# Latent attention and ternary layer on eight cores: a step's scores made ahead of the turned probabilities, and three changes to the last ternary tiles

### Which function is being tuned?

```python
x = x + tanh(g_xattn[0]) * causal_attention(layernorm(x), ctx, ctx)       # 16 heads
x = x + tanh(g_ffn[0])   * experts(layernorm(x))                          # 8 experts, top 2
x = x + tanh(g_xattn[1]) * latent_attention(ctx, layernorm(x), mask)      # third layer
x = x + tanh(g_ffn[1])   * ternary_ffn(layernorm(x))                      # fourth layer

def latent_attention(x, latents, mask, ...):   # 16 heads of 64, all in float32
    xn, ln = layernorm(x) * g + b, layernorm(latents) * g + b
    q  = rmsnorm(heads(ln @ Wq)) * scale
    kv = concatenate([xn @ Wkv, ln @ Wkv])     # 64 + 64 keys of a sequence
    k, v = rmsnorm(heads(kv[keys])), heads(kv[values])
    attn = softmax(where(mask, q @ k.T, -max))
    return (attn @ v) @ Wout + bout

def ternary_ffn(x, w_gate, w_up, w_down):      # 128 -> 512 -> 128
    # activations rounded to 8 bits by row, weights rounded to -1, 0, 1
    return bitlinear(silu(bitlinear(x, w_gate)) * bitlinear(x, w_up), w_down)
```

### What was edited?

The two blocks at the end of a step's TensorE program change places: the scores of group s-6 are made first, and then the probabilities of group s-8 are turned. For the last two tiles of the ternary layer the up product goes to a PSUM bank of its own (before, gate and up product of a tile shared one). For the last tile the two rounding instructions, `xr` and `xq`, are VectorE's instead of GpSimd's. Sizes, types and the number of instructions stay.

```diff
     def tensor_rest(pe, s):
-        if live(s, 8, G):
-            g, b = s - 8, s % 2
-            pe.wait_ge(probs_normed, g + 1)
-
-            pe.wait_ge(v_copied, min(g + 2, G))
-            for u in range(4):
-                mm = pe.transpose(ps_vp[:, u * P:(u + 1) * P], probs_n[:, b, u], c.ident[:])
-            mm.then_inc(probs_turned, 1)
         if live(s, 6, G):
...
             mm.then_inc(scores_done, 1)
+        if live(s, 8, G):
+            g, b = s - 8, s % 2
+            pe.wait_ge(probs_normed, g + 1)
+
+            pe.wait_ge(v_copied, min(g + 2, G))
+            for u in range(4):
+                mm = pe.transpose(ps_vp[:, u * P:(u + 1) * P], probs_n[:, b, u], c.ident[:])
+            mm.then_inc(probs_turned, 1)
...
-    def bank_of(t):
-        return banks[t == NT - 1]
+    def bank_of(t, lag=None):
+
+        return banks[2] if lag == UP and t >= NT - 2 else banks[t == NT - 1]
...
-            pool.tensor_scalar(xr[:, b], z[:, b, :], scale[:, b], ROUND, ALU.mult, ALU.add).then_inc(xr_done, 1)
+            if t < NT - 1:
+                pool.tensor_scalar(xr[:, b], z[:, b, :], scale[:, b], ROUND, ALU.mult, ALU.add).then_inc(xr_done, 1)
...
-            pool.wait_ge(xr_done, t + 1)
-            if t >= 2:
-                pool.wait_ge(x_turned, t - 1)
-            pool.tensor_scalar(xq[:, b], xr[:, b], ROUND, LEVELS, ALU.subtract, ALU.min).then_inc(xq_done, 1)
+            if t < NT - 1:
+                pool.wait_ge(xr_done, t + 1)
+                if t >= 2:
+                    pool.wait_ge(x_turned, t - 1)
+                pool.tensor_scalar(xq[:, b], xr[:, b], ROUND, LEVELS, ALU.subtract, ALU.min).then_inc(xq_done, 1)
...
+            if t == NT - 1:
+                dve.wait_ge(size_steps, 4 * (t + 1))
+                dve.wait_ge(xq_done, t)
+                dve.tensor_scalar(xr[:, b], z[:, b, :], scale[:, b], ROUND, ALU.mult, ALU.add).then_inc(xr_done, 1)
+                dve.wait_ge(xr_done, t + 1)
+                dve.wait_ge(x_turned, t - 1)
+                dve.tensor_scalar(xq[:, b], xr[:, b], ROUND, LEVELS, ALU.subtract, ALU.min).then_inc(xq_done, 1)
...
-        tern = ternary(Mem(nc, ctx, "ternary_"), banks[1], (banks[6], banks[0]), c, a, xres, perc, out)
+        tern = ternary(Mem(nc, ctx, "ternary_"), banks[1], (banks[6], banks[0], banks[1]), c, a, xres, perc, out)
```

More of the change, by code:

```diff
@@ L1588, in ternary @@
     for bank in banks:
-        of_bank = [use for use in USES if bank_of(use[1]) is bank]
+        of_bank = [(lag, t) for lag, t in USES if bank_of(t, lag) is bank]
         BEFORE.update(zip(of_bank[1:], of_bank))
@@ L1702, in tensor @@
             lag, t = use
-            ps = bank_of(t)
+            ps = bank_of(t, lag)
             if use in BEFORE:
@@ L1738, in vector @@
                 dve.wait_ge(hr_done, t - 1)
-            dve.scalar_tensor_tensor(hid[:, b], bank_of(t)[:], back[:, b, 2:3], swish[:], ALU.mult, ALU.mult).then_inc(hid_done, 1)
+            dve.scalar_tensor_tensor(hid[:, b], bank_of(t, UP)[:], back[:, b, 2:3], swish[:], ALU.mult, ALU.mult).then_inc(hid_done, 1)
         t = tile(s, NORM)
```

### What does the profiler show before the change?

How to read it: one execution, slowest core, us unless ns; L and a number is a source line. 1 busy time by engine, 2 the same in 40 slices (tenths; PEclk the granted TensorE clock), 3 DMA queues, 4 the chain that set the end, 5 groups by cost and what they waited for, 6 DMA issues and landing times.

```text
span 369.6 us, 9614 instructions; the slowest of 8 cores (367.1 to 369.6 us)
## 1 busy us (share of the span) xinstructions
PE 309.9 (84%) x3370; PEld 222.9 (60%) x3370; DVE 277.5 (75%) x698; ACT 246.7 (67%) x662; POOL 200.7 (54%) x237
## 2 busy tenths in 40 slices
PE   7879986217999998957889999999999999987873
PEld 3457765103777776524667677777877777765631
DVE  4567985796897777345587878889999997966663
ACT  2578986433756666034789897979989898886232
POOL 5697987134463410367747576786856575512130
PEclk9989999556999999996899999999999999999996
DMA  7613233575222351110000000000000000000000
GB/s 158 205 55 95 70 106 108 166 198 108 44 52 59 47 41 30 30 28 0 17 2 16 2 8 10 2 18 2 16 3 9 3 9 3 9 2 8 3 7 22
DMA packets 12514, 16.35 MB, mean 44 GB/s; under 512 B 1986, under 2 KB 9540, under 8 KB 12468
## 3 DMA queue, kind: packets, MB, share of 16 engines
q1 hardware_dynamic: 10004, 12.66, 11.9%
q0 software_dynamic: 1248, 2.56, 5.0%
q10 hardware_dynamic: 1216, 0.53, 0.5%
HBM read 13.19 MB, written 2.56 MB: 43 GB/s over the span
## 4 chain that ended last, share of the span: by engine, by line
PE 42%; DVE 20%; ACT 12%; issue 11%; POOL 5%; DMA 3%; ACTq 0%; DVEq 0%; POOLq 0%
ACT probs L1216 5%; PE bank L939 4%; PE bank L940 4%; PE bank L941 4%; DVE perceiver_square_sums L1293 4%; PE bank L1369 3%; DVE perceiver_qk_n L1285 3%; PE bank L967 3%; DVE perceiver_neg_peak L1256 2%; PE bank L1434 2%; PE bank L1480 2%; DMA experts_rows_blk<-z_out,row_of 2%; PE bank L1502 2%; PE bank L1423 2%; PE bank L1357 2%
## 5 line engine op out<-in xcount | busy, mean ns | idle before, releaser
L1172 POOL TENSOR_TENSOR perceiver_rnorm<-perceiver_square_sums,half_pow 128x8 f32<-128x8 f32 x48 | 81.6, 1708 | 18.8 <-DVE perceiver_square_sums L1293 18.5
L1216 ACT ACTIVATE probs<-bank,perceiver_neg_peak 128x128 f32<-128x128 f32 x128 | 45.2, 367 | 4.1 <-DVE perceiver_neg_peak L1256 3.9
L1293 DVE TENSOR_REDUCE perceiver_square_sums<-perceiver_squares 128x8 f32<-128x512 f32 x48 | 31.6, 681 | 16.8 <-ACT perceiver_squares L1183 16.7
L919 POOL DMA_INDIRECT experts_rows_blk<-z_out,row_of x23 | 22.9, 995 | 38.5 <-PE bank L949 25.1
L1357 PE MATMUL bank<-w_h,perceiver_z_h 128*128 128x256 bf16 (+1 forms) x144 | 42.0, 291 | 1.6 <-DVE oT L1264 1.3
L1359 PE MATMUL bank<-w_h,perceiver_z_l 128*128 128x256 bf16 (+1 forms) x144 | 41.8, 290 | 0.0
L1358 PE MATMUL bank<-w_l,perceiver_z_h 128*128 128x256 bf16 (+1 forms) x144 | 41.8, 290 | 0.0
L1285 DVE SCALAR_TENSOR_TENSOR perceiver_qk_n<-perceiver_rnorm,bank 128x512 f32<-128x512 f32 x48 | 32.1, 682 | 5.2 <-POOL perceiver_rnorm L1172 5.2
L1183 ACT ACTIVATE perceiver_squares<-bank 128x512 f32<-128x512 f32 x48 | 27.9, 619 | 3.7 <-PE bank L1359 3.4
L1151 POOL DMA_INDIRECT perceiver_expert_y<-sorted_y,slot x16 | 15.8, 985 | 25.3 <-DMA sorted_y<-experts_rows_blk 21.9
L1216 ACT ACTIVATION_READ_ACCUMULATOR probs<-bank,perceiver_neg_peak 128x1 f32 x128 | 26.3, 205 | 0.0
(11 more groups left out here) (268 smaller groups left out, 907.6 us busy)
## 6 DMA issues: line engine op xcount, KB each, us to landing
attention_raw<-split_w SPq DMA_DIRECT2D x16, 480.0 KB, 4.1
sorted_y<-experts_rows_blk SPq DMA_DIRECT2D x23, 64.0 KB
ternary_raw<-tern_w SPq DMA_DIRECT2D x1, 768.0 KB, 7.2
z_out<-z_rows SPq DMA_DIRECT2D x8, 64.0 KB, 1.9
perceiver_w_out<-perc_out SPq DMA_DIRECT2D x1, 512.0 KB
out<-xres SPq DMA_DIRECT2D x8, 64.0 KB, 1.6
experts_rows_blk<-z_out,row_of POOLq DMA_INDIRECT x23, 3.7
ctx_rows<-ctx ACTq DMA_DIRECT2D x1, 320.0 KB, 6.0
```

The costliest lines, as they stand in the source:

```text
L1172: pool.tensor_tensor(rnorm[:, b], square_sums[:, b], c.half_pow[:, 0:8], ALU.pow).then_inc(rnorm_done, 1)
L1216: act.activation(probs[:, b, u], scores[:, u // 2, u % 2, :], ACT.Exp, bias=neg_peak[:, b, u:u + 1], accum_out=sums[:, b, u:u + 1]).then_i ...
L1293: dve.reduce_sum(square_sums[:, b], squares[:, b].rearrange("p (h d) -> p h d", d=D1), AX.X).then_inc(reduced, 1)
```

### How fast was the old version?

| | |
|---|---|
| median of 3 runs | 373.02 us (370.98 to 388.96) |
| the profiled execution's own time | 371.45 us |
| its span, slowest core (all cores) | 369.6 us (367.1 to 369.6) |
| TensorE matmuls (PE), busy | 309.9 us (84%) |
| VectorE (DVE), busy | 277.5 us (75%) |
| ScalarE (ACT), busy | 246.7 us (67%) |
| GpSimd (POOL), busy | 200.7 us (54%) |
| chain that ended last | PE 42%, DVE 20%, ACT 12%, issue 11%, POOL 5%, DMA 3% |

### Faster or slower?

Slower: a run takes 2.1% more time than it did.

The changed kernel takes 380.08 us (median of 4 runs, 378.24 to 380.84) against 372.45 us for the kernel before (4 runs). The ratio is 1.0211, with a 95% interval of 1.0152 to 1.0270: 7.6 to 7.9 us slower.

What follows compares the result with a forecast made beforehand. The prediction took a tight loop chain through TensorE, ScalarE and VectorE, with some 0.1 to 0.2 us of slack, to bound the kernel. Its sum was 373 + 4.5 - 1 - 0.5 = 376 us, range 369.5 to 383.

Steps and rivals of the forecast that it cites:

- slower by over 2%: Whole kernel: the outcome of a time more than 2% above the kernel before, given a chance of 0.20.
- VectorE's peaks gain nothing from earlier scores: Attention loop, 205 to 330 us: VectorE's peaks waited for scores only once, 0.8 us, so earlier scores give little.
- the turned probabilities come later: Attention loop: they end about 0.6 us later; 0.3 us delay per step, on the path in about half of 30: +4.5 us.
- The slack: Loop chain of turned probabilities, ScalarE's copy, product and oT: tight, with some 0.1 to 0.2 us to spare.
- the filled wait for the copied values: TensorE in the loop: scores fill its wait for copied values, 1.5 us in all, giving back about 1 us.
- the tail gains 0.5 us: After the loop: rounding on VectorE and the up product's own bank shorten waits, counted as -0.5 us.

### Why was the prediction right in its direction and short in its size?

**The main cause.** Making a step's scores before the turned probabilities puts 0.6 us of score matmuls into the chain of turned probabilities, ScalarE's copy, product with the values and oT, VectorE's copy of that product out of PSUM. Counted from the last query or key product, the turned probabilities begin 0.71 us later in every second step (0.82 us instead of 0.11 us). Of this 0.40 us is absorbed, and the product starts 0.31 us later, 2.15 us instead of 1.84 us. VectorE, which takes its work in program order, waits for that product before all that follows in the step. With the order changed alone the kernel took 378.51 us, ratio 1.0191, against 1.0211 with the full change; with the old order and only the tail's changes it took 373.80 us, ratio 1.0036. With GpSimd's row fetches inside the loop left out, so that they disturb nothing, the attention loop (the first oT copy to the last) took 161.7 us in the new order and 157.0 us in the old one: 4.7 us. That a late product costs by itself was shown with the old order kept: a filler matmul of about 0.22 us ahead of the product lengthened the loop by 3.3 us, to 160.3 us, and the same filler behind it by 1.1 us, to 158.1 us.

**The forecast** was 376 us in a range of 369.5 to 383, slower by 3 us. The time is inside it and on the side that was forecast, but the loss is 7.6 us. It falls to "slower by over 2%", which had a chance of 0.20, though the interval of the ratio, 1.0152 to 1.0270, holds 2% too. Step by step:

- That VectorE's peaks gain nothing from earlier scores: this held. They had waited 0.8 us in all for scores, once between 205 and 330 us, and with the scores first this wait is gone from the list (core 6), so there was no more to gain.
- That the turned probabilities come later, with 0.3 us on the path in about half of some 30 steps, +4.5 us: this held, with 4.7 us measured and the product 0.31 us late. The way to it was in part luck. The slack was put at 0.1 to 0.2 us, and 0.40 us was absorbed. 3.6 us of the 4.7 us lie in the running steps; 1.1 us lie in the last five step intervals, where the attention drains (23.2 us instead of 22.1 us), and these the forecast did not look at. There TensorE has nothing left to turn beside the copy, and two of these intervals are each about 0.7 us longer.
- That the filled wait for the copied values gives back 1 us: this missed. The 4.7 us is the net cost with that wait filled, and nothing had to be taken off it; the forecast had also used the same wait once already, as 0.28 us, to come from 0.6 us to 0.3 us. TensorE's 1.5 us of waits for the copied values went, and 3.7 us of waits for the copied probabilities came on a core whose signals were not held up (core 6).
- That the tail gains 0.5 us: this missed. The rounding did become 0.75 us quicker, but VectorE's roundings delayed the swish of the tile before by 0.63 us. The last up product stands behind filler matmuls as feared: the last hidden product waited 1.05 us for it instead of 0.83 us, and started 6.07 us behind the last tile's `z` instead of 5.84 us. So the tail lost 0.23 us.
- Not foreseen at all: the new order meets a hold-up of TensorE's signals. On the four cores of one die, four times in the loop, ScalarE's and VectorE's starts behind TensorE come late while GpSimd issues an indirect fetch. In the old order the turned probabilities have been signalled before this begins, and the step is longer by 0.2 to 0.5 us; in the new order they fall into it, and the step is longer by 0.8 to 1.2 us (6.2 to 6.6 us instead of 5.4 us). Without the late fetches the new order takes 375.42 us, ratio 1.0090 against 1.0191 with them, so they cost 3.7 us; in the old order they cost 1.2 us. The difference, 2.5 us, is a cost of the order. The times alone leave it uncertain by about as much; the loops of the four cores concerned, 3.5 to 4.2 us longer with the fetches in the new order and 1.0 to 1.5 us in the old one, carry it.

The sum: 4.7 us for the late product, 2.5 us for the held signals, 0.2 us for the tail, 7.4 us in all, against 7.6 to 7.9 us measured. What failed in the forecast is its list of terms: it held the right main term, took 1.5 us off that was not to be had, and lacked the one at 2.5 us.

**What was thought and fell on the way.** That TensorE's wait for ScalarE's copy is itself the cost: with half of the scores ahead of the turns and half behind that wait was gone, yet the loop took 161.2 us, since new breaks of 0.17 us in TensorE's stream took the wait's place and the product began just as late, after 2.16 us. That the scores' own waits cost when they come first: with only these moved ahead the loop stayed at 157.0 us.

### What carries over to other kernels?

In a loop of several engines, look at what stands between a producer and the copy that its consumer needs, and keep enough of the same engine's work between the two to cover it: here it was about 1 us from the last turn to the product that needs the copy, and the 0.6 us of scores were part of that cover. Before moving a block, follow the thing that it now delays as far as the engine that takes its work in order (here VectorE's copy oT), and ask whether that engine waits there already; if it does, what is left of the delay is paid: here 0.31 us of lateness came back as 0.19 to 0.36 us in every second step. Read all cores, not only the slowest one: a step that is long on one die alone pointed to a second cause which the slowest core's sums had mixed with the first.

### What did the runs show of the hardware that was not expected?

**TensorE's signals come late while GpSimd's indirect fetch is under way, on one die.** The trace's records of semaphore updates show it directly. From the start of the last score matmul to its signal it is 0.32 us in nearly every step (0.47 us in one step on most cores). In the changed kernel it is 1.65 to 1.88 us on cores 0 to 3, in each of the four full steps with a fetch, and 0.32 us on cores 4 to 7 in these steps. Its signal and those for the turned probabilities and the turned keys behind it then land 0.06 us apart, at 267.09, 267.15 and 267.21 us in one such step of core 3, and the packets of the fetch issued at 265.51 us appear in the DMA records at 267.14 us. On core 6, where nothing is held, the packets start as late, 1.65 us behind the issue (259.12 and 260.77 us), so the timing of the fetch does not tell the two dies apart. In the kernel before, cores 4 to 7 were the ones held: 1.11 to 1.36 us instead of 0.32 us for the scores' signal, and nothing on the turned probabilities, which were signalled before. Cores 0 and 1 showed a single, short one (0.69 and 0.66 us). In the run with the order alone it was cores 4 to 7 again, with 1.64 to 2.01 us. In the two orders without late fetches no signal of the scores took over 0.48 us on any core. So the fetches are needed for it. Whether TensorE itself stands still or only its signals do, the trace cannot say, as the ends of its matmuls are modelled. Why one die is held and the other not, at the same phase of the same program, stays open, and so does whether the fetch could be put where no signal falls into it; that was not tried.

The Trainium skill, page "Perfetto Trace Analysis", section "DMA Instruction — SWDGE (GPSIMD)", says that the end shown for such an instruction is when the last descriptor has been written and not when data moves. The trace agrees: the fetch issued at 265.51 us is shown for 0.94 us, and its packets start at 267.14 us.

**A break of 0.17 us in TensorE's stream goes with a change of tile shape, and not with a wait.** The kernel with half of the scores ahead of the turns and half behind has two such breaks in each step, 4.2 and 4.0 us of "issue" in 24 steps each between 205 and 330 us. Between the turns and the second half of the scores the program has no wait at all, and the loading of weights stands idle for 0.17 us in all 24 steps; what changes is the tile, from 128*128 to 64*64 (core 2):

```profile
258.01 0.21 PEld L1503 LDWEIGHTS bank<-perceiver_kT,perceiver_qT 64*64 64x64 f32 x8 [0.17 <-issue]
```

In the new order the turned keys follow the turned probabilities, both 128*128. There the program does wait, and in 11 of 12 steps there is no break, in one it is 0.11 us. From the masks to the scores, both 64*64, there is none either, though the type changes from bf16 to float32. No run changes the shape alone, so this stays a reading of these rows.
